# A recommendation tower: w1 and w2 exchange their raw buffers, tables 3 and 4 are split sooner, and the Gram of a tile stands under one branch

### Which function is being tuned?

```python
e = jnp.stack([tbl_0[ids[:, 0]], ..., tbl_25[ids[:, 25]]], axis=1)
combined = jnp.concatenate([dense[:, None, :], e], axis=1)        # 2048 x 27 x 128
interactions = jnp.einsum('bfd,bgd->bfg', combined, combined)
z = jnp.concatenate([dense, interactions[:, iu, ju]], axis=1)     # 351 pairs
h = jnp.concatenate([z, dense], axis=1)
h = jnp.maximum(h @ W_top1 + b_top1, 0.0)                         # 607 -> 512
h = jnp.maximum(h @ W_top2 + b_top2, 0.0)                         # 512 -> 256
y = h @ W_top3
```

### What was edited?

The raw w1 lies in the home of `pairs` and the raw w2 in that of `gram`, and the home of `pairs` is sized so that w1 fits. SP loads w2 when the last table has been split, no longer behind the gathers of the second tile. ScalarE splits w2 first, copies the first tile's two halves of the Gram, splits w1, then copies the second tile's. VectorE makes w2's rest first, w1's behind the dense rows' sum, then the pad columns, and the dense rows' rest last; ScalarE waits for the pad columns only before its first turn. ScalarE makes hi of table 4 before it takes unit 0, and VectorE lo of tables 3 and 4 before the one-hots of table 2. In TensorE's loop the two halves of a tile's Gram stand under one conditional.

```diff
@@ -116,7 +116,7 @@
         ident = sb("ident", [P, P])
         zero = sb("zero", [P, 1])
         gram = sb("gram", [P, SIDE, 2, QUADS])
-        pairs_home = sb("pairs", [P, max(SHARE * COLUMNS, max(CHUNKS) * D)])
+        pairs_home = sb("pairs", [P, max(SHARE * COLUMNS, max(CHUNKS) * D, 3 * H1)])
         pairs = pairs_home[:, 0:SHARE * COLUMNS].rearrange("l (j c) -> l j c", j=SHARE)
 
         top_in = sb("top_in", [P, 4, 2, PAIR], f32r)
@@ -139,8 +139,8 @@
         pairs_row = pairs_home[:, :]
         w1_dense = h2[:, :, :].rearrange("p a n -> p (a n)")
 
-        w1_raw = gram_row[:, 0:3 * H1].rearrange("p (k n) -> p k n", k=3)
-        w2_raw = pairs_row[:, 0:N1 * H2].rearrange("p (k n) -> p k n", k=N1)
+        w1_raw = pairs_row[:, 0:3 * H1].rearrange("p (k n) -> p k n", k=3)
+        w2_raw = gram_row[:, 0:N1 * H2].rearrange("p (k n) -> p k n", k=N1)
 
 
         whole = CHUNKS[0] * D
@@ -263,14 +263,14 @@
             load_dense(0)
             sp.wait_ge(onehot_ready, 2 * HALVES)
             spread_ids(1, 0)
+            sp.wait_ge(lo_made, ONE)
+            sp.dma_start(w2_raw, w2.rearrange("(k p) n -> p k n", p=P)).then_inc(w2_ready, 16)
 
             for g in range(NG):
                 sp.wait_ge(gathered[1][g], 16 * GROUP)
-            sp.wait_ge(lo_made, ONE)
             sp.dma_start(w1_raw, w1[D:D + 3 * P, :].rearrange("(k p) n -> p k n", p=P)).then_inc(w1_ready, 16)
             sp.dma_start(w1_dense, w1[0:D, :]).then_inc(w1_dense_ready, 16)
             sp.dma_start(w1_twice[:, :], w1[D + 3 * P:D + 3 * P + D, :]).then_inc(w1_dense_ready, 16)
-            sp.dma_start(w2_raw, w2.rearrange("(k p) n -> p k n", p=P)).then_inc(w2_ready, 16)
             sp.dma_start(b2_sb[:, :], b2.rearrange("(a n) -> a n", a=1).to_broadcast([P, H2])).then_inc(vectors_ready, 16)
             sp.dma_start(w3_sb[:, :], w3.rearrange("(a n) o -> a (n o)", a=1).to_broadcast([P, H2]))\
               .then_inc(vectors_ready, 16)
@@ -420,11 +420,10 @@
                 act.activation(h1_parts(f)[0], work_ps[H1_BANK[f]].rearrange("p (a n) -> p a n", a=2), ACT.Relu)\
                    .then_inc(h1_hi_made, 1)
 
-            for u in range(IN_EMB_T + 1):
+            for u in range(OWN_HOMES):
                 table_hi(u)
             act.wait_ge(lo_made, IN_EMB_T)
             take_onehot(0, 0)
-            table_hi(4)
             take_slots(0, 0, 0)
             take_slots(0, 0, 1)
             take_onehot(0, 1)
@@ -452,23 +451,24 @@
             take_onehot(0, 9)
             take_slots(0, 1, 2)
             take_slots(0, 1, 3)
+            act.wait_ge(w2_ready, 16)
+            act.activation(w2_sb[0][:, :, :], w2_raw, ACT.Copy).then_inc(w_hi_made, 1)
+
+            act.wait_ge(w_lo_made, 1)
+            for u in range(2):
+                take_gram(0, 0, u)
             act.wait_ge(w1_ready, 16)
             act.activation(w1_sb[0][:, 0:3, :], w1_raw, ACT.Copy).then_inc(w_hi_made, 1)
-
-            act.wait_ge(w_lo_made, 1)
-            for i in range(2):
-                for u in range(2):
-                    take_gram(0, i, u)
+            for u in range(2):
+                take_gram(0, 1, u)
             act.wait_ge(w1_summed, 1)
             act.activation(w1_sb[0][:, 3, :], w1_dense, ACT.Copy).then_inc(w_hi_made, 1)
-            act.wait_ge(w2_ready, 16)
-            act.activation(w2_sb[0][:, :, :], w2_raw, ACT.Copy).then_inc(w_hi_made, 1)
-            act.wait_ge(columns_made, 2)
 
             with act.Fori(1, STEPS) as b:
                 take_onehot(b, 0)
                 take_slots(b, 0, 0)
                 take_slots(b, 0, 1)
+                act.wait_ge(columns_made, 2)
                 take_turn(b - 1, 0)
                 take_onehot(b, 1)
                 put_dense(b)
@@ -589,15 +589,15 @@
             table_lo(0)
             table_lo(1)
             table_lo(2)
-            first_onehot(2)
             table_lo(3)
             table_lo(4)
+            first_onehot(2)
             for u in range(3, ONE):
                 first_onehot(u)
                 if u + 2 < ONE:
                     table_lo(u + 2)
             dve.wait_ge(w_hi_made, 1)
-            dve.tensor_tensor(w1_sb[1][:, 0:3, :], w1_raw, w1_sb[0][:, 0:3, :].bitcast(f32), ALU.subtract)\
+            dve.tensor_tensor(w2_sb[1][:, :, :], w2_raw, w2_sb[0][:, :, :].bitcast(f32), ALU.subtract)\
                .then_inc(w_lo_made, 1)
             make_table(1, 0)
             make_table(1, 1)
@@ -605,16 +605,16 @@
             dve.wait_ge(w1_dense_ready, 2 * 16)
             dve.tensor_tensor(w1_dense, w1_dense, w1_twice[:, :], ALU.add).then_inc(w1_summed, 1)
             dve.wait_ge(w_hi_made, 2)
+            dve.tensor_tensor(w1_sb[1][:, 0:3, :], w1_raw, w1_sb[0][:, 0:3, :].bitcast(f32), ALU.subtract)\
+               .then_inc(w_lo_made, 1)
+            dve.wait_ge(w_lo_made, 2)
+            dve.memset(pairs[:, :, FILLED:FILLED + 1], 1.0).then_inc(columns_made, 1)
+            dve.memset(pairs[:, :, FILLED + 1:COLUMNS], 0.0).then_inc(columns_made, 1)
+            dve.wait_ge(columns_made, 2)
+            dve.wait_ge(w_hi_made, 3)
             dve.wait_ge(w1_summed, 1)
             dve.tensor_tensor(w1_sb[1][:, 3, :], w1_dense, w1_sb[0][:, 3, :].bitcast(f32), ALU.subtract)\
                .then_inc(w_lo_made, 1)
-            dve.wait_ge(w_hi_made, 3)
-            dve.tensor_tensor(w2_sb[1][:, :, :], w2_raw, w2_sb[0][:, :, :].bitcast(f32), ALU.subtract)\
-               .then_inc(w_lo_made, 1)
-            dve.wait_ge(w_lo_made, 3)
-            dve.memset(pairs[:, :, FILLED:FILLED + 1], 1.0).then_inc(columns_made, 1)
-            dve.memset(pairs[:, :, FILLED + 1:COLUMNS], 0.0).then_inc(columns_made, 1)
-            dve.wait_ge(columns_made, 2)
             dve.wait_ge(vectors_ready, 2 * 16)
             dve.sem_inc(y_made, 1)
 
@@ -794,8 +794,8 @@
 
             with pe.Fori(0, STEPS + 1) as b:
                 for i in range(2):
-                    for u in range(2):
-                        with pe.If(b > 0):
+                    with pe.If(b > 0):
+                        for u in range(2):
                             gram_products(b - 1, i, u)
                 with pe.If(b < STEPS):
                     pe.wait_ge(consts_made, len(row_i) + 2)
```

### What did one profiled run look like?

The page is one execution under the profiler, slowest core; times in us unless marked ns, Lnnn a source line. Parts: engine busy times, 40 slices in busy tenths (PEclk is TensorE's granted clock), DMA queues, the critical chain, the costliest instruction groups (busy, mean ns, idle before and its releaser), DMA issues.

```text
span 379.7 us, 15229 instructions
## 1 busy us (share of the span) xinstructions
PE 340.2 (90%) x6472; PEld 325.0 (86%) x6472; DVE 243.6 (64%) x308; ACT 147.4 (39%) x305; POOL 248.6 (65%) x265
## 2 busy tenths in 40 slices
PE   0078676999999999999999999999999999999996
PEld 0077565999889997999989998999989998999996
DVE  3559766797547926597357936597357926696133
ACT  2246543543334314533335224533334315523431
POOL 6737778777777777777777776677767776770000
PEclk9999998999999999999999999999999999999999
DMA  7985729543232424233233432333232332110000
GB/s 167 244 196 158 173 71 288 160 111 103 57 96 78 111 77 92 76 89 96 64 98 79 104 87 67 82 94 87 71 86 76 111 80 60 49 48 7 0 2 1
DMA packets 20607, 36.05 MB, mean 95 GB/s; under 512 B 7698, under 2 KB 9490, under 8 KB 20596
## 3 DMA queue, kind: packets, MB, share of 16 engines
q1 hardware_dynamic: 12260, 18.84, 18.3%
q0 software_dynamic: 8192, 16.79, 17.5%
q10 hardware_dynamic: 144, 0.26, 0.6%
HBM read 35.87 MB, written 0.01 MB: 94 GB/s over the span
## 4 chain that ended last, share of the span: by engine, by line
PE 83%; DMA 6%; DVE 4%; issue 3%; SPq 1%; ACT 1%; POOL 1%; DVEq 0%; POOLq 0%
PE oh_ps L672 39%; PE work_ps L698 14%; PE work_ps L745 11%; PE tr_ps L683 6%; PE work_ps L787 5%; PE work_ps L710 3%; DMA emb_t<-table 3%; DVE onehot L526 2%; DVE lo L539 1%; PE work_ps L727 1%; DMA gram<-w 1%; DMA pairs<-table 1%; SPq L240 1%; POOL emb L315 1%; DMA emb<-table,ids_sb 1%
## 5 line engine op out<-in xcount | busy, mean ns | idle before, releaser
L315 POOL DMA_INDIRECT emb<-table,ids_sb x256 | 247.7, 968 | 92.1 <-issue 77.8
L526 DVE TENSOR_TENSOR onehot<-ids_b,rows_ps 125x1024 fp32r<-125x1024 int32 (+1 forms) x160 | 189.9, 1240 | 35.2 <-PE oh_ps L672 29.6
L672 PE MATMUL oh_ps<-onehot,hi 125*128 125x256 f32 x656 | 166.2, 292 | 28.9 <-issue 21.2
L672 PE MATMUL oh_ps<-onehot,lo 125*128 125x256 f32 x656 | 161.1, 284 | 0.0
L672 PEld LDWEIGHTS oh_ps<-onehot,hi 125*128 125x128 f32 x656 | 126.0, 192 | 32.6 <-issue 22.6
L672 PEld LDWEIGHTS oh_ps<-onehot,lo 125*128 125x128 f32 x656 | 126.4, 193 | 0.0
L377 ACT ACTIVATE emb_t<-oh_ps 128x256 f32<-128x256 f32 x80 | 51.2, 643 | 107.7 <-PE oh_ps L672 106.0
L698 PE MATMUL work_ps<-emb_t 128*32 128x26 f32 x4096 | 55.8, 196 | 7.5 <-ACT gram L398 3.5
L698 PEld LDWEIGHTS work_ps<-emb_t 128*32 128x32 f32 x4096 | 47.2, 110 | 16.4 <-issue 9.1
L566 DVE SCALAR_TENSOR_TENSOR top_in<-work_ps,top_in 128x512 fp32r<-128x512 f32 x14 | 9.6, 688 | 56.1 <-ACT top_in L420 56.1
L393 ACT ACTIVATE emb_t<-tr_ps 128x512 f32<-128x512 f32 x64 | 43.3, 748 | 0.0
(11 more groups left out here) (108 smaller groups left out, 237.7 us busy)
## 6 DMA issues: line engine op xcount, KB each, us to landing
ids_b<-ids_t SPq DMA_DIRECT2D x39, 256.0 KB
emb<-table,ids_sb POOLq DMA_INDIRECT x256, 2.5
emb_t<-table SPq DMA_DIRECT2D x3, 448.0 KB
dense_sb<-dense_t SPq DMA_DIRECT2D x8, 128.0 KB
emb<-table SPq DMA_DIRECT2D x2, 448.0 KB
gram<-table SPq DMA_DIRECT2D x2, 448.0 KB
pairs<-table SPq DMA_DIRECT2D x2, 448.0 KB
gram<-w SPq DMA_DIRECT2D x1, 768.0 KB
```

The costliest lines, as they stand in the source:

```text
L315: pool.indirect_dma_start(emb[:, i, s, :], None, tables[t], bass.IndirectOffsetOnAxis(ap=ids_sb[:, i, t:t + 1], axis=0),).then_inc(gathere ...
L526: dve.tensor_tensor(onehot[:, n % ONEHOT_BUFFERS, 0:h, :], ids_b[0:CHUNK_ROWS, u, :].unsqueeze(1).to_broadcast([CHUNK_ROWS, h, PAIR]), row ...
L672: mm = pe.matmul(oh_ps[u % 2][:, 0, :], part[:, CHUNK_BASE[u] + chunk, :], onehot[:, (HALVES * u + s) % ONEHOT_BUFFERS, c, :], start=chunk ...
```

### How long did it take before?

| | us |
|---|---|
| median of three runs | 379.1 |
| lowest, highest | 377.99, 379.31 |
| the profiled execution | 381.57 |
| its span, first to last instruction | 379.7 |

### Did it help?

Change in run time: -0.7%.

The changed kernel takes 377.17 us (median of 20 runs, 374.12 to 378.92), the kernel before 379.22 us (20 runs, 377.99 to 381.3): a ratio of 0.993, with a 95% interval of 0.9909 to 0.9951, so 1.9 to 3.5 us faster. The forecast was 374.8 us, the range 371.9 to 377.9 us. The profiled execution took 377.57 us, near its median; the one of before, 381.57 us, was slower than all 20 timed runs beside it. So the two traces differ by 4.0 us where the medians differ by 2.05 us, and what follows accounts for the traces; the sizes of effects are taken from the timed runs where there are any.

A forecast was written before the change was run, and what follows sets the result against it. TensorE, busy 90% of the span, plus the start-up was taken as the bound; 0.6 (tables) + 3.4 (exchange) + 0.3 (clock) = 4.3 us saved from 379.1 gives 374.8 us, range 371.9 to 377.9 us.

The forecast's parts named there:

- The first matmul: TensorE's start-up: starts at 21.2 us as now or at 13.4 us; costed at nothing, covered by VectorE's new order.
- block 3: Code block stepped over on the first pass: if fetched, TensorE starts at 21.2 us; if not, at 13.4 us.
- a missing block: Rival: skipped code is absent at the second pass's Grams, stalling TensorE 1.5 to 5 us; 378.0 us, chance 0.15.
- the emptied store: Rival: the jump throws away fetched code, so blocks 0 to 3 come again in the second pass; 388 us, chance 0.08.
- The tables: Start-up: tables 3 and 4 split sooner, table 4 landing at 23.1 us, table 5 split at 30.0; gain 0.6 us.
- The exchange: First copies of the Gram: w2 raw replaces w1 there, TensorE goes on at 58.86 us; 3.4 us, clock 0.3 more.
- only makes the w1 loads (SP, 54.35 us) earlier: Second tile's gathers: starting at 25.4 instead of 29.18 us, they land some 3 us sooner, helping only the w1 loads.
- The fixed pace: Second tile's 16 gathers: assumed evenly paced, so the last lands some 3 us before the present 54.2 us.
- the one that mentioned a new wait: Rival: table 4 lands after 24 us, VectorE loses up to 1.7 us; 377.1 us at worst, chance 0.12.
- Fewer branches: Two conditionals less in each of 9 passes: set at 0, bounded above by 1.3 us.
- the cases they name: Range ends: table 4 landing early or an early start giving earlier splits, 372.3 us, chance 0.10; missing block, 378.0 us.

The follow-up runs named there:

- gathers_late: The changed kernel with the gathers of the second tile held until six tables are split: 380.33 us, ratio 1.0024 to the kernel before.
- four_branches: The changed kernel with its Grams under four conditionals a pass again: 376.98 us, ratio 0.992 to the kernel before.
- one_branch: The changed kernel with all four Grams of a pass under one conditional: 382.69 us, ratio 1.0068 to the kernel before.
- exchange_only: The kernel before with only the exchange of the raw w1 and w2 buffers, old table order, four conditionals: 379.03 us, ratio 0.9978.

### Why was the prediction right, and where its steps failed?

**The first matmul: right in the number, half right in the reading.** 13.4 us were foretold and 13.63 measured. But the prediction had a start at 13.4 only if block 3 was not fetched, and a start at 21.2 us if it was. The trace has seven packets of q8 as before, the second and third back to back, so block 3 seems to have been fetched all the same, and the start was early nevertheless: the 7 to 9 us between the packets of before (2.5, 9.3 and 17.9 us) seem to go with each step into a new block, not with each block. Nor is it clear that the tables set the start: in the nine profiles with two branches it lies at 13.49 to 14.26 us, up to 1.9 us behind the end of the second split (12.09 and 13.94 us in gathers_late), and in six of them the profile names no cause. That nothing was to be had from it in the new order is not refuted by four_branches. Neither rival about code came true in this kernel: q8 has no packet near 60 us. The first, a missing block, exists all the same, as one_branch shows with a longer jump; the second, the emptied store, stays possible. The Trainium skill ("Runtime: NRT & Kernel Launch", Instruction fetch mechanics) says that code is held in a window of two pages and that a taken branch out of it stalls on a fetch. The 11.0 us of one_branch agree with the stall, while a window of two pages does not fit this loop, whose code came in six packets by 51 us and which then runs to 362 us without another.

**The tables: right in its own terms.** Table 4 landed at 23.43 us (23.1 estimated), table 5 was split at 30.19 us (30.0).

**The exchange: right.** w2's rounding part began at 55.30 us (56.0), the third Gram at 58.21 us (58.86), the second step at 62.50 us (62.7). The clock kept its level. By itself, though, the exchange gained 0.1 to 1.6 us (exchange_only), not 3.7: the wait was removed as foretold, and what stood close behind it was not.

**The step that failed** is the sentence that the gathers' earlier start "only makes the w1 loads (SP, 54.35 us) earlier". It looked at the 16 gathers of the second tile and not at the next 16 on the same queue, which the second step's transposes need. POOL goes through all 32 without a pause from its start on, and in the trace before its last gather was issued at 73.03 us, 2.3 us before TensorE came to the third and fourth groups of its transposes (75.34 us); a gather takes about as long to land (2.57 us in the trace after), so there was no slack. A TensorE that is 4.6 us earlier meets a POOL that is 1.2 us (first gather of the second step, 50.67 instead of 51.85) to 2.2 us (last, 70.86 instead of 73.03) earlier. The difference, 2.4 us, is about the 2.6 us of the two waits. exchange_only and gathers_late show the same from both sides. The fixed pace was a second error in that sentence: the second tile's gathers were to have landed 3 us sooner, and SP, which waits for them, went on only 1.1 us sooner (53.28 against 54.35 us); the last section says where the rest went. And the wait for w1 that the sum was to save was itself one behind POOL's list. None of my rivals was this mechanism; the one that mentioned a new wait had the landing of table 4 in its place, and its 377.1 us is the measured time only by accident.

**Fewer branches** I set at 0, with 1.3 us as bound, because no gap stands at the boundaries of the Grams. By the traces they are worth about 1.6 us, beyond the bound. A cost needn't be a gap at that place.

So 0.6 + 3.4 + 0.3 us at the second step (4.6 measured in the trace), less 2.6 us for the gathers, plus 1.9 us later. The range held, with two errors of opposite sign in the sum, and it held by luck: the measured 377.17 us lies outside the 373.3 to 375.8 us that the forecast gave its own mechanism, and inside the range only because the upper end was taken from the missing block, which did not occur. (The ends, 371.9 and 377.9 us, are also not quite those of the cases they name, 372.3 and 378.0.) Against the medians the forecast was 2.4 us too low. The profile that I read was 2.4 us above its kernel's median, and a saving read from it may have been more than the typical execution has to give; what made that execution slow is not known. And the parts don't add: alone they give 0.9914, 0.9934 and 0.9978, 6.6 us of gain in sum, together 2.7 or 3.3 us (0.993 and 0.9912). The likely reason is that all of them shorten the same chain, which runs through POOL's gathers with the wait for w1 or without it.

### What carries over to other kernels?

When a wait on the critical engine is removed, follow every queue that feeds it past the stage that changes: here POOL's 32 gathers had no slack left at the second step and became the bound as soon as TensorE came earlier. Ask first when the feeding queue can start. How a first pass steps over code has a price of its own: with four steps TensorE started at 21 us, with two at 14, and with one as early, but with 11 us of stalls a pass later.

### What was not expected of the hardware?

POOL's gathers are normally issued in 0.94 us each. Those that start early in one of VectorE's splits take 1.8 to 2.0 us. In the changed kernel's timeline:

```profile
30.19 1.22 DVE L539 TENSOR_TENSOR lo<-gram,hi 125x1024 fp32r<-125x1024 f32 x1
30.29 1.94 POOL L315 DMA_INDIRECT emb<-table,ids_sb  x1 [0.30 <-issue]
...
33.59 1.22 DVE L539 TENSOR_TENSOR lo<-pairs,hi 125x1024 fp32r<-125x1024 f32 x1
...
33.78 1.85 POOL L315 DMA_INDIRECT emb<-table,ids_sb  x1 [0.31 <-issue]
...
36.98 1.22 DVE L539 TENSOR_TENSOR lo<-gram,hi 125x1024 fp32r<-125x1024 f32 x1
...
37.17 1.84 POOL L315 DMA_INDIRECT emb<-table,ids_sb  x1 [0.30 <-issue]
...
40.51 1.23 DVE L539 TENSOR_TENSOR lo<-pairs,hi 125x1024 fp32r<-125x1024 f32 x1
...
40.57 1.98 POOL L315 DMA_INDIRECT emb<-table,ids_sb  x1 [0.30 <-issue]
```

Each of the four splits costs POOL about 1 us; beside the comparisons, which take one operand from PSUM (`rows_ps`), the gathers keep their 0.94 us, and so does one that starts just before a split (17.71 us, split at 17.90). How long the gather takes follows from how much of the split is left: in the 14 traces, up to 50 us, every gather that starts 0.2 to 1.17 us before a split's end is done 0.80 to 0.82 us after that end (for instance 46.59 us, 0.47 us before the end, 1.28 us long), while those that start in no split take 0.94 or 0.95 us, but for two of 1.10 us near 3 us. So a gather's issue seems to be held until the split is over. Between its start on the second tile and 50.67 us POOL lost 3.9 us to the four splits and 0.3 us to a fifth (46.59 us) in this trace; in the trace before it lost 2.7 us to three (34.17, 37.55 and 47.22 us, 1.82 to 1.86 us each). The difference, 1.5 us, is where 1.4 us of POOL's 2.6 us earlier start went. The Trainium skill says this of the pair ("Advanced Engine Details and Errata", GPSIMD Details): POOL shares a read and a write interface with VectorE and conflicts with its instructions that have two SBUF inputs. The trace agrees, with up to 1.0 us a gather. Whether moving the splits off the gathers' starts gains that time wasn't tried.
